# Transposed scores of two heads from disjoint row halves of the array

## The diff under test

In `pair_scores` each of the two products takes only the rows of its own head, 64 rows for head 0 and 50 rows (from row 64 on) for head 1, of `k4` as of `q_head`. The zero rows are no longer read there. `pair_max` is unchanged, and so are the zero fill of `q_even` and `q_odd`, the order of the work and all waits.

```diff
@@ -2058,9 +2058,10 @@
                 kk = LAST if kt == NT - 1 else T
                 pair_free(PAIRED.index(("score", n, 0)))
                 pe_.wait_ge(ring_read, through_ring("shift", g, c))
-                for j in range(2):
+                for j, rows in enumerate(head_rows):
                     at = (first + j) * BANK
-                    last = mm(ps[0:kk, at:at + CH], k4[0:T, g, T * kt:T * kt + kk], q_head[j][:, g, CH * c:CH * (c + 1)])
+                    last = mm(ps[0:kk, at:at + CH], k4[rows, g, T * kt:T * kt + kk],
+                              q_head[j][rows, g, CH * c:CH * (c + 1)])
                 last.then_inc(s3_ps, 1)
```

## What the kernel has to compute

```python
def gqa(x, wq, wk, wv, wo, n_kv):
    ...
    scores = jnp.einsum('bhqd,bhkd->bhqk', q, k) / jnp.sqrt(jnp.float32(D_K))
    attn = jax.nn.softmax(scores, axis=-1)
    out = jnp.einsum('bhqk,bhkd->bhqd', attn, v)
    out = out.transpose(0, 2, 1, 3).reshape(B, S, D_MODEL)
    return out @ wo
routing_input = x.mean(axis=1)
logits = jax.nn.relu(routing_input @ r_w1 + r_b1) @ r_w2 + r_b2
sel = jnp.argmax(jax.nn.softmax(logits, axis=-1), axis=-1)
```

## Baseline

| what | value |
|---|---|
| median of 3 runs | 1110.62 us (1109.84 to 1111.16) |
| profiled execution, its own time | 1112.01 us |
| profiled execution, span of the slowest core (core 4) | 1110.1 us |
| spans of the eight cores | 1104.8 to 1110.1 us |
| mean granted TensorE clock, core 4 | 0.921 |
| TensorE matmuls busy over the span | 940.3 us (85%), 5316 |
| VectorE busy | 820.6 us (74%) |
| ScalarE busy | 698.8 us (63%) |

### One profiled run, no edit

How to read it: one execution, slowest core, us unless ns; L and a number is a source line. 1 busy time by engine, 2 the same in 40 slices (tenths; PEclk the granted TensorE clock), 3 DMA queues, 4 the chain that set the end, 5 groups by cost and what they waited for, 6 DMA issues and landing times. The chain is left out here.

```text
span 1110.1 us, 17167 instructions; the slowest of 8 cores (1104.8 to 1110.1 us)
## 1 busy us (share of the span) xinstructions
PE 940.3 (85%) x5316; PEld 696.9 (63%) x5316; DVE 820.6 (74%) x3390; ACT 698.8 (63%) x1106; POOL 206.0 (19%) x296
## 2 busy tenths in 40 slices
PE   2689999999989999999889998984668447899896
PEld 2567887878767777777667766661346334555554
DVE  1365555667996779987999898957996569777761
ACT  0288888789977888888878876851323122455453
POOL 0000000002223134234413432331564000000000
PEclk9889999999999999999999998997778658899898
DMA  4332111111121221111111111000000100000000
GB/s 116 77 90 64 39 26 26 27 41 37 33 62 38 61 64 26 27 26 26 26 27 27 27 26 26 1 1 1 1 1 4 22 5 0 1 1 1 1 7 13
DMA packets 40696, 31.22 MB, mean 28 GB/s; under 512 B 16579, under 2 KB 40222, under 8 KB 40606
## 3 DMA queue, kind: packets, MB, share of 16 engines
q1 hardware_dynamic: 39302, 29.02, 11.6%
q10 hardware_dynamic: 1304, 1.11, 0.3%
HBM read 4.36 MB, written 0.52 MB: 4 GB/s over the span
## 5 line engine op out<-in xcount | busy, mean ns | idle before, releaser
L1655 PE MATMUL ps<-pt_whole,v_all 114*128 114x342 f32 x864 | 279.1, 459 | 0.0
L1655 PEld LDWEIGHTS ps<-pt_whole,v_all 114*128 114x128 f32 x864 | 162.3, 195 | 67.9 <-issue 5.4
L1310 DVE CUSTOM_DVE_ANT_0 rings<-rings 114x1025 f32<-114x1025 f32 x144 | 182.5, 1267 | 5.0
L800 ACT ACTIVATE rings<-ps 114x1026 f32<-114x1026 f32 (+1 forms) x146 | 149.9, 1027 | 52.5 <-PE ps L1655 28.6
L800 ACT ACTIVATE pt_whole<-ps 114x1026 f32<-114x1026 f32 x144 | 148.2, 1029 | 52.0 <-PE ps L1903 49.5
L940 ACT ACTIVATE rings<-rings,rowmax 114x1025 f32<-114x1025 f32 x144 | 166.2, 1154 | 17.9 <-DVE rowmax L1310 17.6
L1903 PEld LDWEIGHTS ps<-ident,rings 114*114 114x114 f32 x1296 | 137.3, 135 | 37.2 <-issue 22.1
L1903 PE MATMUL ps<-ident,rings 114*114 114x114 f32 x1296 | 150.3, 261 | 0.0
L1307 DVE TENSOR_SCALAR rings<-rings 114x1025 f32<-114x1025 f32 x144 | 102.4, 711 | 45.4 <-ACT rings L800 30.9
L1039 ACT ACTIVATE big<-ps 114x684 f32<-114x684 f32 (+1 forms) x108 | 74.9, 739 | 90.8 <-PE ps L1655 90.6
L1655 PE MATMUL ps<-k_all,q_high 128*114 128x342 f32 x432 | 113.3, 371 | 5.3 <-DMA q_rest<-pair_rest 5.1
(11 more groups left out here) (272 smaller groups left out, 1500.7 us busy)
## 6 DMA issues: line engine op xcount, KB each, us to landing
q_high<-pair_high SPq DMA_DIRECT2D x96, 85.5 KB, 2.1
q_rest<-pair_rest SPq DMA_DIRECT2D x96, 85.5 KB, 2.2
k_all<-pair_high SPq DMA_DIRECT2D x48, 85.5 KB, 2.1
k_all<-pair_rest SPq DMA_DIRECT2D x48, 85.5 KB, 2.2
base<-in_position_table SPq DMA_DIRECT2D x1, 513.0 KB
w_vo<-in_L_attn_Wv ACTq DMA_DIRECT2D x1, 512.0 KB
w_o<-in_L_attn_Wo ACTq DMA_DIRECT2D x1, 512.0 KB
routes<-in_L_ffn_W_q SPq DMA_DIRECT2D x2, 256.0 KB
```

The source lines that it names most:

```text
L800: return nc.scalar.activation(dst, src, ACT.Copy)
L1310: nc.vector.tensor_tensor_reduce(out=mring[:, s % 3, 0:SEQ], in0=ring[:, s % 2, 0:SEQ], in1=mring[:, s % 3, 0:SEQ], scale=-1.0 / math.sqrt ...
L1655: return nc.tensor.matmul(out_, lhsT, rhs, start=start, stop=stop)
```

## Timing with the edit

The kernel now needs 5.6% more time.

| | before | after |
|---|---|---|
| median of 4 runs | 1110.27 us | 1172.8 us |
| ratio, 95% interval | | 1.0555 (1.0538 to 1.0572) |
| profiled execution, its own time | 1112.01 us | 1173.09 us |
| span of the slowest core | 1110.1 us | 1171.2 us |
| mean granted clock of that core | 0.921 | 0.854 |

The account below looks back on a forecast made before the run. The prediction took a loop between TensorE and ScalarE to set the pace, about 2.6 us per quad. Savings of 5, 1.5 and 1 us made 7.5 gross, less 1.5 for the clock: 1104.5 us, range 1099 to 1111.

Parts of the forecast that it names:

- The second product starts with the first: In a score pair of the routed attention, both products stream at once through separate rows; before, they start 0.15 us apart.
- A pair then takes 0.15 instead of 0.31 us: Each score pair was to occupy TensorE's array for about 0.15 us instead of 0.31.
- stretches at the half clock save double: Where TensorE runs at half clock, the saving was to be double, about 1 us in all.
- The score pair on the loop is worth 0.15 us per quad: The first score pair, on the TensorE-ScalarE loop, saves 0.15 us per quad; the second, in the exponential's shadow, saves nothing.
- 7.5 before the deduction: Gross saving: 5 us from loop-paced quads, some 1.5 from the last quads, about 1 from half-clock stretches; 1.5 us then deducted.
- my 35 and 9 quads: About 35 of 45 first-pass quads paced by the loop, 5 us; last 9, nearly all TensorE, some 1.5 us.
- A further fall of the clock costs 1.5 us; at worst three falls of 3.5 us each: More TensorE idleness lowers some cores' clock, 1.5 us; at worst falls at three more stage boundaries, about 3.5 us each.
- My strongest rival: Clock falls at three more stage boundaries, weight loads not ahead, pairs save nothing: near 1120 us; slower overall given 0.17.

## Afterwards

### Why the prediction was wrong

The prediction was 1104.5 us (1099 to 1111), faster by 6; measured were 1172.8 us, slower by 62.5.

**The main cause.** The score pairs of half height (64 and 50 rows), set between full products (114 rows), kept TensorE's clock from rising. It stood at 1.2 GHz (granted 0.50) from 951 to 1134 us, over 41 of the 45 quads that have a first pass, where the kernel before ran at 2.4 GHz but for two stretches of about 7 us. A quad (two score pairs, two first-pass pairs and the values step) took 4.1 instead of 2.6 us, and 61.5 us were lost by the end of quad 40. The experiment that shows it: the changed kernel, with two blocks of 24 full products thrown in to lift the clock, one near 953 us and one near 1032 us, took 1112.1 us and from 957 us on ran the same stream at 1.00, but for about 3 us behind TensorE's pause near 1028 us. The same two blocks in the kernel before only cost time (1115.7 against 1110.3 us). With the first block alone the changed kernel took 1131.6 us, slow from that pause on.

**How much is clock and how much is passage.** From rows of the kernel before at 1.2 GHz, a quad with full products needs 0.43 + 6 x 0.285 + 0.42 us for its eight products and 1.30 us for the values, 3.86 us. So of the 1.5 us that a quad lost, about 1.25 come from the clock itself, and 0.24 are passages net of the streaming saved. This split is worked out, not run.

**"The second product starts with the first": right.** At either clock their starts lie at most 0.01 us apart.

**"A pair then takes 0.15 instead of 0.31 us": wrong, the term that was left out.** I priced the pair as if it stood among its like, and put the passages between full and half height at nothing. At such a passage the next product starts only 0.07 us before the one ahead of it ends, where full products in a row overlap by 0.21 us at 1.2 GHz, and its weight load, which ran ahead under a product before, starts only with it. At 1.2 GHz the pair and the following full pair take 1.40 us against 1.14, at 2.4 GHz 0.84 against 0.62. The Trainium skill states this in TensorEngine Tiling (Array Packing), Key Properties: a change of the tiling mode drains TensorE. The trace agrees, at about 0.27 us for each at 1.2 GHz. Before the change a quad had two such passages (into the values step, whose products lie in four column groups of the array, and out of it); now it has five. So "stretches at the half clock save double" was wrong as well: there a quad became longer, 4.1 against 3.86 us.

**"The score pair on the loop is worth 0.15 us per quad": right, under a condition I took for granted.** The loop runs from the first score pair through its exponential to the second first-pass pair; the condition is the full clock. At 2.4 GHz the exponential starts 0.45 us after the pair's start where it took 0.61, the passages use up the 0.2 us per quad in which TensorE had stood still, and a quad takes 2.45 instead of 2.59 us. In the last quads, without first pass, it is 1.38 us (1152.83 to 1154.21) against 1.52 (1091.16 to 1092.68). Over the kernel that was 3.6 us with the clock lifted by blocks in both kernels (1112.1 against 1115.7 us), where I had summed 7.5 before the deduction. At 0.14 us for each of my 35 and 9 quads it would have been 6.2 us; why it was less is not shown.

**"A further fall of the clock costs 1.5 us; at worst three falls of 3.5 us each": this step failed.** I treated the clock as something that falls in a pause and comes back by itself after some 7 us, since it did so in the kernel before. What mattered is what brings it back. In the kernel before it fell twice as well, and came back under eight to twelve full products in a row and the values behind them. The changed stream holds a raised clock (1.00 from 957 to 1028 us with a block put in) but does not raise a fallen one. So one fall near 949 us, which both kernels have, cost 184 us of half clock. A product of 64 rows and 2 columns put ahead of each score pair of the kernel before, with all other products full, gave the same standstill at 0.50 and 1211.3 us; running the two halves one after the other gave it too, at 1201.9 us. With the halves in both passes, and no more passages in a quad than before the change, the clock stayed down as well (1142.7 us).

The Trainium skill, TensorE: Matmul & The Clock Gate, Part 1, says that the throttled clock is the default and that activity releases it. The trace agrees with that direction: a block of full products raised the clock from 0.50 to 1.00. But the busy column of the profile does not tell that activity: it read 19.00 of 19.00 us at 0.50, and 17.3 of 19.00 us at 1.00. My strongest rival, that the thinner stream lets the clock fall at three more stage boundaries while the weight loads no longer run ahead, put 1120 us on both; its direction was right, its size a sixth of the loss, and it too had the clock come back after each fall.

**What stays open.** How the passages and the thin pairs each weigh in what the clock sees is not separated. Each kept it down without the other, but the added passages were tried without thin pairs only together with the small half-height products that make them, and thin pairs without added passages only with the two passages at the values step.

### What to carry to other kernels

Before two small products are laid side by side in the array, count the passages between tilings that this adds to the stream: between full products two passages cost more here (0.54 us at 1.2 GHz) than the second product did (0.285). Then ask what will raise the clock after the next pause of TensorE: a stream that holds 2.4 GHz may be unable to regain it, and here the half clock cost far more (some 1.25 us per quad) than the pair could save (0.14). A quick test is a short block of full products put in behind the pause; if the kernel gets faster by doing more, as here from 1172.8 to 1112.1 us, and the granted clock rises with it, the clock is the cause.

### What the runs showed of the hardware

- The granted clock depends on its history. The same interleaved stream ran for 180 us at 1.2 GHz and, with a block of 24 full products ahead, for 70 us at 2.4 GHz.
- TensorE's busy time, 99 to 100% at a granted clock of 0.50 and 91% at 1.00, did not tell whether the clock would rise; the distances between starts do show the passages (0.42 against 0.28 us at 1.2 GHz).
- A product of 2 columns and half height between full ones is not cheap: with two of them per quad, a quad took 4.7 us at 1.2 GHz, against 3.86 worked out for full products alone.
- Two products in disjoint rows, 64 and 50, start within 0.01 us of each other, and such pairs in a row follow each other as single products do (0.28 us at 1.2 GHz).
